# Extra TensorE products at the start of both attentions of a two-layer transformer kernel

## The chip, the cores and the metric

One core of one Trainium2 chip. The metric is the device time of one execution in microseconds (us), the median of several. The profile is one further execution, taken by the hardware profiler.

## The reference

Two transformer layers over one sequence of 2048 tokens with 128 channels, all in float32, each followed by a residual sum and a layer norm. The attentions are causal with 16 heads of 8 channels; layer 0 has rotary positions and 4 key/value heads, repeated for the 16 query heads. Layer 0's MLP is a GELU with 512 hidden units, layer 1's a gated SiLU and two further 512 x 512 GELU layers.

```python
q, k = _rope(q), _rope(k)
scores = jnp.einsum('bhtd,bhsd->bhts', q, k) / scale
scores = jnp.where(causal, scores, -jnp.inf)
probs = jax.nn.softmax(scores, axis=-1)
attn = jnp.einsum('bhts,bhsd->bhtd', probs, v)
x = _layernorm(x + attn_out, axis=-1)
x = _layernorm(x + ffn_out, axis=-1)
```

## The kernel before

The kernel is written for each engine by hand, with semaphores. Each engine has one queue of instructions, which it works through in order; the order around the change is written out in the lists STEPS, BLOCKS, START_DONE and DONE.

*Phases.* Layer 0: projections of four chunks of 512 tokens (`project`, L572 to L592), each query and key split into three bfloat16 parts and stored to device memory (`store_parts`, L340), from where the four heads of a quad are loaded as rows of Qn, Kn, Qr and Kr (L349). Then the attention, the output product and the MLP; layer 1 the same, with its projections between the MLP of layer 0 and the attention.

*The attention* runs over four quads g of four heads. A quad needs two things of TensorE:

- *Maximum blocks.* The softmax's row maxima come from products of their own. `max_block` makes one of the 72 blocks of a quad: for each pair of heads two products (L616) of 48 rows, at partitions 0 and 64, into a pair of PSUM banks of MX, and on the diagonal four more that add the mask (L622, from `tri`). VectorE reduces each block (`max_chunk`, L1075). There are BUFS = 2 pairs of banks, so block n waits until block n - 2 is reduced (s_red). After a chunk's blocks VectorE makes the negative maxima in three parts (L1080 to L1090), TensorE turns them (`max_rows`, L633), ScalarE copies them (L905) and a DMA puts them as three more rows beside the queries.
- *Steps.* A quad has NSTEP = 36 steps: one tile of 128 keys against a chunk of 512 queries, on the diagonal fewer queries. Step u makes the transposed scores of the four heads (`scores`, L651: 51 rows, heads alternately at partitions 0 and 64), into a ring of three banks ST; ScalarE takes the exponential (L928); on the diagonal GpSimd clears what is masked (L480); two steps later TensorE sums the values (`sums`, L672 on the diagonal, L680 elsewhere) in the bank OT.

`step` (L685) sets TensorE's order: scores of head 0, some maximum blocks, scores 1, half of the sums of step u - 2, scores 2, more blocks, scores 3, the other half. The first chunk has 3 steps, the next 7, then 11 and 15, so STEP0 = [0, 3, 10, 21]; CUT = STEP0[2] + TPC = 14. Blocks of the next quad are made between the steps of the one before, about two a step. The first quad of a layer has none before it: its first blocks (6 to 16; in layer 0 from 0) stand alone in `attention` (L724), and steps 0 to 13 then carry three or four blocks each (MAX_END[0] is 6, START_DONE[0] 17):

```python
CUT = STEP0[2] + TPC
for b in range(MAX_END[0] if L else 0, START_DONE[0]):
    max_block(L, 0, b)
steps(L, 0, 0, CUT, new=True)
```

START_DONE, the number of blocks done when step u begins, is 17, 20, 23, 27, 31, 34, 38, 42, 45, 48, 51, 54, 57, 60, 63 for u = 0 to 14. In layer 1 the blocks 0 to 5 are made within `mlp0_and_project`, between two projections.

Layer 0 waits ahead of its attention until keys and values of all four chunks are taken (s_uk, s_took). `ident16` and `tri` are bfloat16 tiles of 128 x 128 and 128 x 512; they are ready when s_c16 is 2.

Of the kernel before, what the change touches and what calls it, by code (L numbers as in the profile page):

```python
# [27 lines left out]
NC = T // CH  # L28
# [95 lines left out]
CUT = STEP0[2] + TPC  # L124
# [46 lines left out]
def program(nc, x_in, xT_in, pack, rows, cos, sin, out):  # L171
    with ExitStack() as ctx:
        def sb(name, shape, dt=F32):
            return ctx.enter_context(nc.sbuf_tensor(name, shape, dt))

        def psum(name, shape):
            return ctx.enter_context(nc.psum_tensor(name, shape, F32))

        def sem(name):
            return ctx.enter_context(nc.semaphore(name))  # L180
# [12 lines left out]
        ident16 = sb("ident16", [P, P], BF16)  # L193
        halves = sb("halves", [P, 2, 2 * P])
        tri = sb("tri", [P, 2, 2 * P], BF16)
# [41 lines left out]
        OT = psum("OT", [P, 512])  # L237
# [33 lines left out]
        s_took = sem("s_took")  # L271
# [49 lines left out]
        def q_src(c):  # L321

            return (Qn, c * CH) if c < NC - 1 else (Qr, 0)
# [104 lines left out]
        def _(pool):  # L428
# [41 lines left out]
            def clear_early(L, g, u):  # L470

                G = QUADS * L + g
                if not (L == 0 and g == 0 and u == DIAG[0]):
                    pool.wait_ge(s_tri, len(DIAG) * G + DIAG.index(u))

                pool.wait_ge(s_exp, FILL[L, g, u, 3] + 1)
                pool.tensor_tensor(waited[:, :], mhalf[:, :], mhalf[:, :], ALU.add)  # L477
                for _, _, col in STEPS[u][1]:
                    p = probs[:, u % SLOTS, :, col:col + P]
                    ins = pool.affine_select(out=p, in_=p, compare_op=ALU.is_ge, fill=0.0, base=0,  # L480
                                             pattern=[[0, 4], [1, P]], channel_multiplier=-1)
                ins.then_inc(s_tri, 1)
# [74 lines left out]
        def _(pe):  # L557
# [38 lines left out]
            def max_block(L, g, b):  # L596

                n = NMAX * (QUADS * L + g) + b
                c, i, a0, pairs, k, width = BLOCKS[b]
                Q, at = q_src(c)  # L600
                K = Kr if c == NC - 1 else Kn
                if b == 0 or BLOCKS[b - 1][0] != c:
                    if c == NC - 1:
                        pe.wait_ge(s_qr, 32 * (QUADS * L + g + 1))
                    else:
                        pe.wait_ge(s_n[c], 64 * (QUADS * L + g + 1))
                if c == NC - 1 and BLOCKS[b - 1][4] != k or b == MAX_END[2]:
                    pe.wait_ge(s_kr[k], 32 * (QUADS * L + g + 1))
                if n >= BUFS:
                    pe.wait_ge(s_red, n - BUFS + 1)  # L610
                for p in range(pairs):
                    a = a0 + p
                    dst = [MX[:, 2 * (n % BUFS) + h, p * width:(p + 1) * width] for h in range(2)]
                    for h in range(2):
                        rows = slice(ROWS * h, ROWS * h + MROW)
                        mm = pe.matmul(dst[h], Q[rows, a, at + i * P:at + (i + 1) * P],  # L616
                                       K[rows, a, k * CH:k * CH + width], start=True, stop=k < c)
                    if k == c:
                        for part, n0 in enumerate((0, P // 2)):
                            for h in range(2):  # L620
                                rows = slice(ROWS * h, ROWS * (h + 1))
                                mm = pe.matmul(dst[h][:, i * P + n0:(i + 1) * P], pick[part][rows, :],  # L622
                                               mask[part][rows, :], start=False, stop=part == 1)
                mm.then_inc(s_max, 1)

            def max_rows(L, g, c):
                n = NC * (QUADS * L + g) + c
                fill = FILL[L, g, "rows", c]
                pe.wait_ge(s_nmax, n + 1)
                if fill >= RING:  # L630
                    pe.wait_ge(s_exp, fill - RING + 1)
                for i in range(TPC):
                    mm = pe.matmul(ST[0:12, fill % RING, i * P:(i + 1) * P],  # L633
                                   nmax[:, c % 2, 4 * i:4 * i + 4, :].rearrange("p j k -> p (j k)"), ident16[:, :],
                                   start=True, stop=True)
                mm.then_inc(s_st, 1)

            def scores(L, g, u, j):
                G = QUADS * L + g
                fill = FILL[L, g, u, j]  # L640
                c, tiles = STEPS[u]
                Q, at = q_src(c)
                K = Kr if c == NC - 1 else Kn
                if u == STEP0[c] and j == 0:
                    pe.wait_ge(s_mq[c % 2], 64 * (2 * G + c // 2 + 1))
                if fill >= RING:
                    pe.wait_ge(s_exp, fill - RING + 1)
                bank = ST[:, fill % RING, :]
                p0 = ROWS * (j % 2)
                for tile, t0, col in tiles:  # L650
                    mm = pe.matmul(bank[:, col:col + CH - t0], K[p0:p0 + MROW + 3, j // 2, tile * P:(tile + 1) * P],  # L651
                                   Q[p0:p0 + MROW + 3, j // 2, at + t0:at + CH], start=True, stop=True)
                mm.then_inc(s_st, 1)
# [31 lines left out]
            def step(L, g, u, more, new):  # L685


                done = START_DONE if new else DONE
                rows_at = START_ROWS_AT if new else ROWS_AT
                first = 0 if u == TURN else done[u]  # L690
                count = done[u + 1] - first
                ahead = 1 if u >= TURN else 0

                def max_blocks(part):

                    if more or not ahead:
                        for b in range(first + (count * part + 1) // 2, first + (count * (part + 1) + 1) // 2):
                            max_block(L, g + ahead, b)

                def sums_before(part):  # L700

                    if u >= LAG:
                        sums(L, g, u - LAG, new, part)
                    elif not new:
                        sums(L, g - 1, NSTEP + u - LAG, False, part)

                scores(L, g, u, 0)
                max_blocks(0)
                scores(L, g, u, 1)
                sums_before(0)  # L710
                if u in rows_at and (more or not rows_at[u][0]):
                    max_rows(L, g + rows_at[u][0], rows_at[u][1])
                scores(L, g, u, 2)
                max_blocks(1)
                if not more and u >= OUT_STEP:
                    out_stages(L, u - OUT_STEP, EARLY)
                scores(L, g, u, 3)
                sums_before(1)

            def steps(L, g, first, end, more=True, new=False):  # L720
                for u in range(first, end):
                    step(L, g, u, more, new)

            def attention(L):  # L724
                for b in range(MAX_END[0] if L else 0, START_DONE[0]):
                    max_block(L, 0, b)
                    if b == MAX_END[0] + BUFS - 1:
                        max_rows(L, 0, 0)
                steps(L, 0, 0, CUT, new=True)
                for g in range(QUADS - 1):  # L730
                    steps(L, g, CUT, NSTEP)
                    steps(L, g + 1, 0, CUT)
                steps(L, QUADS - 1, CUT, NSTEP, more=False)
                for u in range(NSTEP - LAG, NSTEP):
                    for part in range(2):
                        sums(L, QUADS - 1, u, False, part)
# [40 lines left out]
            def last_tiles(L):  # L777

                for tile in range(EARLY, NT + 2):
                    out_stages(L, tile, NT, EARLY)  # L780
                    if tile == EARLY:
                        pe.wait_ge(s_exp, FILLED[L])
                    if tile - EARLY < NC - 1:
                        channels(2 * NC * L + tile - EARLY)
# [81 lines left out]
            for c in range(NC):  # L866
                project(0, c)
            pe.wait_ge(s_c16, 2)
            for L in range(2):
                pe.wait_ge(s_rk if L else s_uk, NC * (L + 1))  # L870
                pe.wait_ge(s_took, NC * (L + 1))
                attention(L)
                last_tiles(L)
                (mlp1 if L else mlp0_and_project)()
# [368 lines left out]
```

## Time and profile before

| | us |
|---|---|
| Median of three runs | 1075.91 |
| Lowest, highest | 1074.15, 1089.39 |
| The profiled execution | 1083.81 |
| Its span, first to last instruction | 1082.0 |
| TensorE (PE) busy | 978.3 |
| TensorE weight loads (PEld) busy | 396.4 |
| VectorE (DVE) busy | 775.7 |
| ScalarE (ACT) busy | 712.9 |
| GpSimd (POOL) busy | 166.5 |

The mean granted clock of TensorE over the span is 0.944 of full speed. Matmuls are pipelined and their ends are modelled, so a record of a product is longer than the time it takes in a row of such. The chain of work that ended last is TensorE for 63% of the span and VectorE for 25%.

### The profile page before, as it was taken

How to read it: one execution, taken by the hardware profiler on the slowest of the kernel's cores; microseconds unless marked ns; L12 is line 12 of the kernel's file. 1: busy time of each engine (PE TensorE's matmuls, PEld its weight loads, DVE VectorE, ACT ScalarE, POOL GpSimd, SP SyncE). 2: the span in 40 equal slices, each digit the busy share in tenths (PEclk: the TensorE clock that was granted, in tenths of full speed). 3: DMA queues.
4: the chain of work that ended last, by engine and by line, in shares of the span. 5: the costliest groups of instructions: out<-in, count | busy, mean ns of one | idle time of the engine just before them, and what ended most of it. 6: DMA issues, size and time to landing. Idle time of an engine off the chain costs nothing.

```text
span 1082.0 us, 22917 instructions
## 1 busy us (share of the span) xinstructions
PE 978.3 (90%) x8800; PEld 396.4 (37%) x8800; DVE 775.7 (72%) x1078; ACT 712.9 (66%) x1368; POOL 166.5 (15%) x323
## 2 busy tenths in 40 slices
PE   6488999999999999997688999999999999999996
PEld 3122333333233334464222332333333344445444
DVE  5988999989989963336999899899899833302202
ACT  2145888888988877743357889888888887322210
POOL 6311002112111311321100121112102212000000
PEclk9557999999999989997689999999999999999998
DMA  6650101001011000006300110110100000000000
GB/s 206 227 179 38 32 21 34 21 27 39 13 35 36 5 2 1 1 2 218 96 2 16 32 39 12 36 32 9 46 21 20 2 2 2 1 0 1 20 1 19
DMA packets 38039, 41.74 MB, mean 39 GB/s; under 512 B 4272, under 2 KB 36272, under 8 KB 37808
## 3 DMA queue, kind: packets, MB, share of 16 engines
q1 hardware_dynamic: 36080, 32.72, 9.7%
q10 hardware_dynamic: 1856, 7.61, 1.9%
q8 instruction: 69, 1.13, 0.4%
q14 instruction: 34, 0.28, 0.1%
HBM read 26.29 MB, written 13.63 MB: 37 GB/s over the span
## 4 chain that ended last, share of the span: by engine, by line
PE 63%; DVE 25%; issue 7%; ACT 2%; DMA 1%; SPq 1%; POOL 0%; DVEq 0%; POOLq 0%; ACTq 0%
DVE maxp L1075 20%; PE OT L680 16%; PE ST L651 13%; PE ST L862 10%; PE MX L616 6%; PE OT L672 5%; PE MX L799 2%; PE MX L622 2%; PE MX L748 2%; PE ST L813 1%; ACT work L928 1%; PE ST L851 1%; PE ST L572 1%; PE MX L767 1%; PE OT L791 1%
## 5 line engine op out<-in xcount | busy, mean ns | idle before, releaser
L928 ACT ACTIVATE work<-ST 128x512 f32<-128x512 f32 (+1 forms) x1152 | 593.3, 574 | 145.9 <-PE ST L651 135.5
L1075 DVE TENSOR_REDUCE maxp<-MX 128x2 f32<-128x1024 f32 (+2 forms) x576 | 633.0, 1159 | 44.2 <-PE MX L622 32.5
L680 PE MATMUL OT<-work,Vq 128*32 128x256 f32 x3072 | 249.3, 397 | 0.0
L616 PE MATMUL MX<-Kn,Qn 48*128 48x512 bf16 (+3 forms) x768 | 186.7, 377 | 46.2 <-DVE maxp L1075 38.6
L651 PE MATMUL ST<-Qn,Kn 51*128 51x512 bf16 (+3 forms) x768 | 216.1, 358 | 2.7 <-ACT work L928 2.5
L651 PE MATMUL ST<-Qr,Kr 51*128 51x512 bf16 (+3 forms) x512 | 146.8, 365 | 0.0
L616 PE MATMUL MX<-Kr,Qr 48*128 48x512 bf16 (+3 forms) x512 | 127.5, 367 | 16.7 <-DVE maxp L1075 16.7
L862 PE MATMUL ST<-work,W 128*128 128x512 f32 x256 | 110.2, 593 | 0.0
L651 PEld LDWEIGHTS ST<-Qn,Kn 51*128 51x128 bf16 x768 | 58.8, 96 | 133.8 <-ACT work L928 101.9
L680 PEld LDWEIGHTS OT<-work,Vq 128*32 128x32 f32 x3072 | 61.0, 109 | 105.4 <-issue 59.9
L672 PE MATMUL OT<-work,Vq 128*32 128x512 f32 (+3 forms) x1024 | 93.3, 461 | 1.9 <-POOL work L480 1.9
L477 POOL TENSOR_TENSOR waited<-mhalf 128x4 f32<-128x4 f32 x96 | 19.0, 198 | 477.8 <-ACT work L928 477.3
L622 PE MATMUL MX<-tri 64*128 64x128 bf16 (+1 forms) x1024 | 91.2, 214 | 0.0
L1102 DVE TENSOR_TENSOR Y<-MX,R 128x512 f32<-128x512 f32 x4 | 2.8, 689 | 116.7 <-PE MX L799 116.7
L480 POOL TENSOR_SCALAR_AFFINE_SELECT work<-work 128x512 f32<-128x512 f32 x128 | 79.7, 634 | 0.2 <-issue 0.2
L616 PEld LDWEIGHTS MX<-Kn,Qn 48*128 48x128 bf16 x768 | 46.5, 97 | 89.7 <-DVE maxp L1075 78.1
L622 PEld LDWEIGHTS MX<-tri 64*128 64x128 bf16 x1024 | 68.2, 100 | 21.1 <-issue 4.4
L862 PEld LDWEIGHTS ST<-work,W 128*128 128x128 f32 x256 | 48.7, 191 | 60.6 <-issue 60.6
L651 PEld LDWEIGHTS ST<-Qr,Kr 51*128 51x128 bf16 x512 | 36.1, 94 | 92.9 <-ACT work L928 59.8
L1128 DVE RECIPROCAL rden<-MX 128x16 f32<-128x16 f32 x32 | 8.2, 258 | 56.9 <-PE MX L748 56.8
L616 PEld LDWEIGHTS MX<-Kr,Qr 48*128 48x128 bf16 x512 | 29.4, 94 | 40.2 <-DVE maxp L1075 34.6
L984 ACT ACTIVATE work<-ST,W 128x512 f32<-128x512 f32 x16 | 11.0, 687 | 43.9 <-PE ST L862 43.9
(105 smaller groups left out, 646.1 us busy)
## 6 DMA issues: line engine op xcount, KB each, us to landing
Kr<-k_all SPq DMA_DIRECT2D x64, 96.0 KB, 2.4
Qn<-q_all SPq DMA_DIRECT2D x48, 96.0 KB, 2.3
Kn<-k_all SPq DMA_DIRECT2D x48, 96.0 KB, 2.4
W<-pack ACTq DMA_DIRECT2D x1, 3658.0 KB, 14.6
q_all<-O SPq DMA_DIRECT2D x8, 384.0 KB, 2.6
k_all<-O SPq DMA_DIRECT2D x8, 384.0 KB, 3.3
q_all<-O SPq DMA_DIRECT2D x8, 256.0 KB, 3.0
k_all<-O SPq DMA_DIRECT2D x8, 256.0 KB, 3.3
```

Of the source, the lines that this page charges most:

```text
L477: pool.tensor_tensor(waited[:, :], mhalf[:, :], mhalf[:, :], ALU.add)
L480: ins = pool.affine_select(out=p, in_=p, compare_op=ALU.is_ge, fill=0.0, base=0, pattern=[[0, 4], [1, P]], channel_multiplier=-1)
L616: mm = pe.matmul(dst[h], Q[rows, a, at + i * P:at + (i + 1) * P], K[rows, a, k * CH:k * CH + width], start=True, stop=k < c)
L622: mm = pe.matmul(dst[h][:, i * P + n0:(i + 1) * P], pick[part][rows, :], mask[part][rows, :], start=False, stop=part == 1)
L651: mm = pe.matmul(bank[:, col:col + CH - t0], K[p0:p0 + MROW + 3, j // 2, tile * P:(tile + 1) * P], Q[p0:p0 + MROW + 3, j // 2, at + t0:at ...
L672: mm = pe.matmul(OT[32 * j:32 * j + 32, t0:CH], Vq[:, tile, j, :], probs[:, u % SLOTS, j, col:col + CH - t0], start=(tile == 0), stop=(u i ...
L680: mm = pe.matmul(OT[32 * j:32 * j + 32, cols], Vq[:, tile, j, :], probs[:, u % SLOTS, j, cols], start=(tile == 0 and part == 0), stop=Fals ...
L748: mm = pe.transpose(MX[:, n % 2, g * P:(g + 1) * P], O[:, g, tile * P:(tile + 1) * P], w("ident"))
L799: mm = pe.matmul(MX[:, c % 2, i * P:(i + 1) * P], hid[:, slot, k, i * P:(i + 1) * P], w(weight, k, D), start=(k == 0), stop=(k == KH - 1))
L862: mm = pe.matmul(half[n % 2], w(weight, k, HID)[:, m * P:(m + 1) * P], hid[:, slot, k, :], start=(k == 0), stop=(k == KH - 1))
L928: act.activation(probs[:, u % SLOTS, j, 0:WIDTH[u]], ST[:, fill % RING, 0:WIDTH[u]], ACT.Exp).then_inc(s_exp, 1)
L1075: dve.reduce_max(maxp[:, c % 2, heads, k].rearrange("p (a h) -> p h a", h=2), MX[:, 2 * (b % BUFS):2 * (b % BUFS) + 2, 0:pairs * width].re ...
```

## The change

`scores` issues its products twice for the first quad of each layer in steps 0 to CUT - 1; the second set writes the same numbers to the same bank. A new function `keep_busy` issues products of `ident16` and `tri` into the bank OT, whose content nobody reads before the first sums overwrite it: two behind each maximum block in the loop of `attention`, and 28 ahead of layer 0, behind a wait until the values of chunks 0 to 2 are taken from PSUM (those of chunk 2 lay in OT).

```diff
@@ scores
-                for tile, t0, col in tiles:
+                for tile, t0, col in tiles * (2 if g == 0 and u < CUT else 1):
@@ between steps and attention
+            def keep_busy(count):
+
+                for _ in range(count):
+                    pe.matmul(OT[:, :], ident16[:, :], tri[:, :, :].rearrange("p a n -> p (a n)"), start=True, stop=True)
+
             def attention(L):
                 for b in range(MAX_END[0] if L else 0, START_DONE[0]):
                     max_block(L, 0, b)
+                    keep_busy(2)
                     if b == MAX_END[0] + BUFS - 1:
                         max_rows(L, 0, 0)
                 steps(L, 0, 0, CUT, new=True)
@@ the end of TensorE's program
             pe.wait_ge(s_c16, 2)
+            pe.wait_ge(s_took, NC - 1)
+            keep_busy(28)
             for L in range(2):
```

## Rows read from the trace of the kernel before

A row of windows reads: start:end and length in us, then busy us and number of instructions of PE, PEld, DVE, ACT and POOL, the granted clock, the DMA engines' busy share and GB/s. A row of a timeline reads: start us, us, engine, line, operation, output <- inputs, shapes, number of instructions merged.

**Rows 1.** The page: granted clock of TensorE in 40 slices of 27 us, in tenths.

```profile
PEclk9557999999999989997689999999999999999998
```

**Rows 2.** Windows of the two starts and after: time, each engine's busy us (x instructions), granted clock, DMA.

```profile
38.50:55.50 17.00, 9.95 (x70) 3.56 (x72) 16.44 (x21) 0.78 (x2) 2.09 (x5) 0.50 0.72 233
55.50:100.30 44.80, 38.63 (x272) 11.96 (x266) 38.65 (x44) 20.56 (x41) 4.72 (x12) 0.62 0.35 127
100.30:121.50 21.20, 17.51 (x176) 5.18 (x175) 21.20 (x19) 15.66 (x29) 1.13 (x3) 1.00 0.07 20
...
525.90:561.70 35.80, 30.19 (x218) 9.79 (x214) 31.73 (x38) 16.97 (x32) 2.93 (x7) 0.66 0.06 17
```

**Rows 3.** VectorE's waits, 38 to 101 us, then 515 to 562: total, times, longest, in us.

```profile
DVE maxp L1075 <- PE MX L616: 4.0, 5, 1.3
DVE maxp L1075 <- PE MX L622: 2.0, 3, 1.0
...
DVE maxp L1075 <- PE MX L622: 2.3, 3, 1.0
DVE maxp L1075 <- PE MX L616: 1.6, 2, 1.3
```

**Rows 4.** Timeline of TensorE, full clock: start us, us, what, [idle before <- releaser].

```profile
103.84 0.39 PE L616 MATMUL MX<-Kr,Qr 48*128 48x512 bf16 x2 [0.74 <-DVE maxp L1075]
...
105.39 0.60 PE L616 MATMUL MX<-Kr,Qr 48*128 48x512 bf16 x2
...
114.18 0.39 PE L616 MATMUL MX<-Kr,Qr 48*128 48x512 bf16 x2 [0.48 <-DVE maxp L1075]
...
115.31 0.58 PE L616 MATMUL MX<-Kr,Qr 48*128 48x512 bf16 x2
```

**Rows 5.** VectorE's timeline, half clock and diagonal blocks.

```profile
79.75 3.49 DVE L1075 TENSOR_REDUCE maxp<-MX 128x2 f32<-128x1024 f32 x3 [0.85 <-PE MX L616]
84.20 1.97 DVE L1075 TENSOR_REDUCE maxp<-MX 128x4 f32<-128x512 f32 x2 [0.96 <-PE MX L622]
...
121.94 2.14 DVE L1075 TENSOR_REDUCE maxp<-MX 128x4 f32<-128x1024 f32 x2 [0.43 <-PE MX L622]
```

**Rows 6.** Timeline, half clock: two products of one row group, back to back.

```profile
94.94 0.50 PE L651 MATMUL ST<-Qn,Kn 51*128 51x384 bf16 x1
...
95.24 0.31 PE L651 MATMUL ST<-Qn,Kn 51*128 51x128 bf16 x1
```

**Rows 7.** Timeline of layer 1's maximum blocks, full clock, then half.

```profile
519.22 0.39 PE L616 MATMUL MX<-Kn,Qn 48*128 48x512 bf16 x2 [0.74 <-DVE maxp L1075]
...
521.48 0.61 PE L616 MATMUL MX<-Kn,Qn 48*128 48x512 bf16 x2 [0.52 <-DVE maxp L1075]
```

**Rows 8.** Timeline where the 28 products come in.

```profile
27.68 1.05 PE L592 MATMUL MX<-W,XT 128*128 128x128 f32 x8
...
35.07 0.29 PE L616 MATMUL MX<-Kn,Qn 48*128 48x128 bf16 x2 [6.34 <-DVE V L1039]
...
38.50 5.90 DVE L1075 TENSOR_REDUCE maxp<-MX 128x4 f32<-128x512 f32 x6
```

**Rows 9.** Windows of 1.7 us of layer 0's start: where the clock rose and fell.

```profile
30.50:32.20 1.70, 0.00 (x0) 0.00 (x0) 1.67 (x3) 0.55 (x1) 1.12 (x1) 0.85 0.95 316
...
84.90:86.60 1.70, 1.70 (x19) 0.57 (x19) 1.23 (x1) 0.65 (x2) 0.00 (x0) 0.59 0.00 0
...
93.40:95.10 1.70, 1.70 (x13) 0.33 (x11) 1.70 (x2) 0.38 (x1) 0.53 (x2) 0.50 0.01 3
```

**Rows 10.** VectorE's timeline where layers 0 and 1 leave attention.

```profile
394.62 0.18 DVE L1090 TENSOR_TENSOR nmax<-mres,nmax 128x16 bf16<-128x16 f32 x1
...
417.46 0.26 DVE L1128 RECIPROCAL rden<-MX 128x16 f32<-128x16 f32 x1 [2.43 <-PE MX L748]
...
862.72 0.19 DVE L1090 TENSOR_TENSOR nmax<-mres,nmax 128x16 bf16<-128x16 f32 x1
...
879.61 0.26 DVE L1128 RECIPROCAL rden<-MX 128x16 f32<-128x16 f32 x1 [2.43 <-PE MX L748]
```

## The prediction

> **What bounds the kernel now.** I read the granted clock by slice first, then windows of the starts of the two attentions, then VectorE's waits there, then timelines. The clock line [rows 1] says where this change can act at all: TensorE has its full clock in nearly every slice, but not in slices 2 to 4 and 19 to 21. These are the starts of the two layers' attentions, where the added products stand. What ends last there is VectorE: in the maximum blocks of layer 0 (38.5 to 55.5 us) it is busy 16.44 of 17.00 us with the clock at half, 0.50, throughout; from 100.3 to 121.5 us, at full clock, 21.20 of 21.20 us. Between, from 55.5 to 100.3 us, it is busy 38.65 of 44.80 us, and the granted clock is 0.62, a mix of the two levels, 1.2 and 2.4 GHz; layer 1 has the same stretch with 31.73 of 35.80 us at 0.66 [rows 2]. So a faster TensorE is worth only the time that VectorE waits for it. Those waits add up to 4.0 + 2.0 = 6.0 us in layer 0 (eight waits) and 2.3 + 1.6 = 3.9 us in layer 1 (five) [rows 3]. 9.9 us is the most that a perfect clock could give back in these stretches, 0.9% of 1082. Whatever is saved there moves all later work forward by as much, since VectorE's reductions run without a gap behind it [rows 2].
>
> **What the change is.** It adds only TensorE work; no wait but one, no DMA and no instruction of another engine. 14 steps a layer have u < CUT (CUT is STEP0[2] + TPC = 10 + 4), so 14 and not 15 are doubled; they hold 16 tiles, times 4 heads: 64 more score products and 6656 x 4 = 26,624 more columns in each layer. keep_busy puts 17 x 2 = 34 products of 512 columns between layer 0's first blocks and 11 x 2 = 22 between layer 1's, and 28 ahead of layer 0.
>
> What 512 columns cost: a pair of a maximum block stands as 0.39 us at full clock and 0.61 at half [rows 7]; the difference is what halving the clock adds, 0.22 us, so 512 columns take 0.22 us at full clock and twice that, 0.43, at half (512 columns at 2.4 GHz are 0.213 us). The two halves of a maximum block use different row groups (partitions 0 and 64) and run together; a doubled product has its twin's rows and runs behind it.
>
> **The 28 ahead.** TensorE's projections end at 27.68 + 1.05 = 28.73 us; the added wait (values of chunk 2 taken) is met by then. Nothing is queued behind on TensorE but the first block at 35.07, which waited 6.34 us for VectorE [rows 8]. 28 x 0.213 = 6.0 us end at 34.7: all of it lies in that gap, cost nothing, if the clock holds. It fell between 30.5 and 32.2 us, when TensorE had done nothing since 28.73 [rows 9]; with products there it should not. If it fell all the same, 28 x 0.43 = 12 us would end at 40.8. VectorE starts to reduce only at 38.50 [rows 8], so at most some 2.7 us would be lost. I take 0, and keep 2.7 for the range.
>
> **Two products behind each first block.** VectorE takes one block per (521.48 - 519.22) / 2 = 1.13 us at either clock [rows 7]. At full clock TensorE needs 0.21 + 2 x 0.21 = 0.64 us of that: hidden. At half clock 0.43 + 0.85 = 1.28 us, 0.15 us more than VectorE: then TensorE would be the bound, at most 28 x 0.15 = 4.2 us over both layers if it never rose. I expect the full clock to hold for most of the stretch, as TensorE then works 0.64 of each 1.13 us, with all 128 rows in the added products, where before a pair of 0.21 stood alone; one fall costs a few tenths. Taken: 0.5 us lost in all. Its worth is that the steps start at full clock.
>
> **The doubled scores, at full clock.** The tight case is three blocks a step. From the block that waited at 114.18 to the next one of the same step, ready at 115.31 + 0.58 = 115.89, are 1.71 us; VectorE needs it two blocks after 114.18, at 2.26 [rows 4]. Between lie one pair of scores that are doubled: + 2 x 0.213 makes 2.14 us, 0.12 below 2.26: still hidden, barely. Behind a diagonal step the sums are longer: 103.84 to 105.39 + 0.60 is 2.15 us [rows 4], with the doubles 2.58, 0.32 late. Six of the 14 steps follow so (u = 2, 3, 4, 9, 10, 11): up to 1.9 us a layer; where four blocks stand in a step VectorE has more to chew, so I take 1.2. From both sides: 0 if the row groups overlap better, 3 us a layer if the 0.12 us does not cover the rest.
>
> The Trainium skill (TensorE: Matmul & The Clock Gate, Part 3: Packing small matmuls - row/col tiling) says that a weight load overlaps running products only when its row group differs; a twin would then show its load. This trace disagrees: two products of one row group start 0.30 us apart at half clock, no more than the 384 columns of the first (0.32) need, so the load was hidden [rows 6]. By the rule each twin would cost some 0.1 us more, and both 0.2 per half step, 2.34 against 2.26 us.
>
> **What it gives back.** VectorE's waits of 9.9 us [rows 3]. Not all go: at full clock a wait of 0.43 us remains at the small diagonal blocks, where at half clock it was 0.96 [rows 5]. I leave 0.7 us a layer standing: 9.9 - 1.4 = 8.5 gained. Sum: -8.5 + 2 x 1.2 + 0.5 = -5.6, say -6 us. What is late next is VectorE itself, at 1.13 us a block.
>
> **Against which time.** The profiled execution took 1083.81 us (span 1082.0 and 1.81 around it), 7.9 above the median of 1075.91. A good part of that is chance: layer 0 goes from its last maximum (394.62) to the sixth tile's reciprocal (417.46) in 22.84 us, layer 1 over the same work (862.72 to 879.61) in 16.89 [rows 10]; slice 15 of the clock line is low, its counterpart 32 is not [rows 1]. That is 5.95 us for one fall of the clock in a place that the change does not touch. The starts, though, look alike in both layers, so I take them as they are for the median run: 1075.9 - 6 = 1070. Within 2% is about what a measurement of this kernel can tell from no change, and that is 1054.4 to 1097.4.
>
> **Rivals.**
> *The clock still swings, nothing gained.* In the steps of before the level rose near 86 us, with TensorE recorded busy through all of 84.9 to 86.6, and by 93.4 it was back at half [rows 9]. If it goes on like this with the doubles, each spell at half costs + 2 x 0.43 = 0.85 us more per step than before, as TensorE is the bound there (waits of 0.85 and 0.96 us [rows 5]). With u = 0 to 9 of both layers, 20 steps, in question and the whole forecast gain of 6 us: a step that stays at half gives up about 0.4 (its share of 8.5) and pays 0.85; five such steps cancel it: 1076, range 1073 to 1079. For it: swings are there; against: the doubles fill just the pauses. The Trainium skill (the same page, A second HAM failure mode: psum-queue depth-cycling) describes a clock that swings because TensorE idles briefly between groups of products; this trace has such a swing, up near 86 us and down by 93.4 [rows 9].
> *TensorE stays at half clock and pays for every twin: slower.* One mechanism, in steps 0 to 9: after the 28 and the block products the clock falls at step 0, and the 51-row products do not raise it. From six steps on it costs more than it brings. At 13 of 20 steps: -6 + 13 x 1.25 = +10, 1086; at all 20, with 4.2 for the blocks, + 23: 1099. For it: from 55.5 to 100.3 TensorE stands as busy 38.63 of 44.80 us and yet had only 0.62 [rows 2]. Against: both layers do rise to full clock in this stretch without any help.
> *All hidden, best case.* No residue of twins: -8.5, and the late fall of the clock absent more often: 1063 to 1067.
>
> **Chances.** Forecast (1066 to 1073) 0.52; swings, no gain 0.23; slower 0.15; best case 0.10. The range 1063 to 1081 leaves out the upper part of the slower case and the tails. Over 2% faster needs 21.5 us, twice what VectorE waits at all: 0.03. Over 2% slower needs nearly all steps at half: 0.05. Within 2%: 0.92.
>
> **What would show it.** Granted clock 1.00 from 28 to about 100 us and 0.9 or more from 515 to 560. VectorE's waits for L616 and L622 down from 6.0 to about 2 us, and 3.9 to about 2. First maximum still at 38.5 us; a start near 41 means that the 28 ran at half clock. VectorE's unbroken row of reductions that began at 100.30 should begin by 95 to 97. Wrong, if windows between 55 and 95 us show 0.50 while TensorE is busy all through: then the twins are on the path.

## The result: 1091.79 us, slower by 1.1%, and the profile after

Twenty runs of the changed kernel have a median of 1091.79 us (1083.66 to 1095.8), those of the kernel before 1075.89 (1074.12 to 1089.39). The ratio is 1.0113, with an interval of 1.0089 to 1.0138. The forecast was 1070, with a range up to 1081: the change loses where a gain was forecast; it stays within 2%, as 0.92 of the chances said. The profiled execution took 1092.26 us, its span is 1090.4. Executions more than 1.5% above their kernel's fastest are left out of all ratios: four of e7's twelve below, its profiled one among them, so that e7 has no landmarks, and three each of e9's and e10's; with these three counted, the means of e9 and e10 equal that of the kernel before within 0.1%.

Granted clock of the changed kernel in 40 slices, from its page, beside [rows 1]:

```profile
PEclk9976999999999999997869999999999999999998
```

The clock did rise: slices 2 to 4 read 9, 7, 6 where they read 5, 5, 7 before, and the mean went from 0.944 to 0.961. TensorE was at half clock for some 36 us less (2 x 0.056 x 1082 = 121 us before, 2 x 0.039 x 1090.4 = 85 after), and yet the kernel took longer. Windows of the same stretches as [rows 2]:

```profile
38.50:55.50 17.00, 14.01 (x84) 3.94 (x86) 16.01 (x20) 0.68 (x2) 2.10 (x5) 0.90 0.71 231
55.50:100.30 44.80, 40.55 (x282) 14.11 (x282) 34.69 (x41) 18.33 (x36) 2.94 (x7) 0.66 0.35 127
100.30:121.50 21.20, 18.96 (x168) 6.36 (x162) 19.84 (x18) 12.92 (x24) 2.93 (x7) 1.00 0.00 1
525.90:561.70 35.80, 31.55 (x216) 10.27 (x217) 28.35 (x30) 15.27 (x28) 2.95 (x7) 0.71 0.07 20
```

In the block stretch the clock is 0.90 instead of 0.50, and VectorE does no more than before: 16.01 of 17.00 us. From 55.5 to 100.3 us VectorE is busy 34.69 us, where it was 38.65, though the clock is a little better, 0.66 against 0.62; TensorE's records now fill 40.55 of 44.80 us. VectorE's waits in layer 0's steps and, over 515 to 570 us, in layer 1's (totals, times, longest), beside [rows 3]:

```profile
DVE maxp L1083 <- PE MX L622: 5.9, 5, 1.8
DVE maxp L1083 <- PE MX L616: 4.4, 4, 1.9
...
DVE maxp L1083 <- PE MX L622: 5.0, 3, 1.8
DVE maxp L1083 <- PE MX L616: 3.5, 3, 1.7
```

10.3 us against 6.0 in layer 0 (0.8 of it still in the blocks), and 8.5 against 3.9 in layer 1: the waits that should have gone grew. VectorE's timeline shows them one by one, beside [rows 5]:

```profile
76.37 4.62 DVE L1083 TENSOR_REDUCE maxp<-MX 128x2 f32<-128x1024 f32 x4 [1.87 <-PE MX L616]
81.67 3.64 DVE L1083 TENSOR_REDUCE maxp<-MX 128x2 f32<-128x1024 f32 x3 [0.68 <-PE MX L616]
86.97 1.97 DVE L1083 TENSOR_REDUCE maxp<-MX 128x4 f32<-128x512 f32 x2 [1.66 <-PE MX L622]
...
96.54 0.20 DVE L1088 TENSOR_REDUCE mx<-maxp 128x16 f32<-128x48 f32 x1
...
111.25 3.49 DVE L1083 TENSOR_REDUCE maxp<-MX 128x2 f32<-128x1024 f32 x3 [0.41 <-PE MX L616]
```

The waits of 0.85 and 0.96 us are now 0.68 and 1.66, the one ahead of them is 1.87 (0.66 before), and even at full clock (111.25 us) one of 0.41 us stands where VectorE ran without a gap before. The third combination of maxima, at 90.93 us before, comes at 96.54.

What the products ahead of the steps did, from TensorE's timeline, beside [rows 7, 8]:

```profile
28.40 6.20 PE L727 MATMUL OT<-tri,ident 128*128 128x512 bf16 x28
34.72 0.23 PE L616 MATMUL MX<-Kn,Qn 48*128 48x128 bf16 x2
...
40.70 0.50 PE L616 MATMUL MX<-Kn,Qn 48*128 48x384 bf16 x2
...
41.29 1.04 PE L727 MATMUL OT<-tri,ident 128*128 128x512 bf16 x2
...
43.27 0.39 PE L616 MATMUL MX<-Kn,Qn 48*128 48x512 bf16 x2
...
43.68 0.60 PE L727 MATMUL OT<-tri,ident 128*128 128x512 bf16 x2
```

The 28 run from 28.40 to 34.60 us at full clock, in the old pause. Then TensorE waited 2.37 us for the first reduction, until 39.13, and the clock was at half from 39 to 42.5 us: a block and its two products took 40.70 to 41.29 + 1.04 = 1.63 us there, and 43.27 to 43.68 + 0.60 = 1.01 a little later, at full clock. The windows that show where the clock fell and came back, beside [rows 9]:

```profile
59.00:61.00 2.00, 1.56 (x16) 0.68 (x14) 2.00 (x3) 1.90 (x4) 0.14 (x1) 1.00 0.40 134
61.00:63.00 2.00, 1.25 (x11) 0.66 (x12) 1.83 (x7) 0.86 (x2) 0.65 (x2) 0.98 0.00 0
63.00:65.00 2.00, 2.00 (x14) 1.02 (x13) 2.00 (x3) 1.18 (x2) 0.00 (x0) 0.50 0.00 1
...
85.00:87.00 2.00, 2.00 (x24) 1.09 (x22) 0.34 (x2) 0.62 (x2) 0.00 (x0) 0.50 0.00 0
...
99.00:101.00 2.00, 2.00 (x19) 0.78 (x19) 1.84 (x2) 1.30 (x3) 0.41 (x2) 0.63 0.00 1
101.00:103.00 2.00, 2.00 (x24) 0.96 (x22) 1.65 (x3) 1.19 (x2) 0.37 (x1) 1.00 0.01 4
```

It held from 42.5 to 63 us and fell as the steps began, when TensorE was recorded busy 1.25 of 2.00 us. From 63 to 81 us it swung. From 81 to 100 us it was at half while TensorE's records fill the time (a record is longer than the time its product takes, so they do not show an array without pauses), and it rose only near 100, as in the kernel before.

### The profile page after: what moved, and what is told of

Read it like the earlier page. It is cut to its first block, busy times and chain, and to the rows that moved or that the text cites. A ratio compares the mean times of both kernels' runs of the same rounds, so it can differ in the third digit from the quotient of the medians.

```text
span 1090.4 us, 23341 instructions
## 1 busy us (share of the span) xinstructions
PE 1009.3 (93%) x9012; PEld 408.2 (37%) x9012; DVE 776.5 (71%) x1078; ACT 713.4 (65%) x1368; POOL 167.1 (15%) x323
## 4 chain that ended last, share of the span: by engine, by line
PE 66%; DVE 22%; issue 7%; ACT 2%; DMA 1%; SPq 1%; POOL 0%; DVEq 0%; POOLq 0%; ACTq 0%
DVE maxp L1083 18%; PE OT L680 16%; PE ST L651 14%; PE ST L868 10%; PE MX L616 7%; PE OT L672 5%; PE MX L622 2%; PE MX L805 2%; PE MX L754 2%; PE ST L819 1%; ACT work L936 1%; PE ST L857 1%; PE ST L572 1%; PE MX L773 1%; PE OT L797 1%
## 5 line engine op out<-in xcount | busy, mean ns | idle before, releaser
L651 PE MATMUL ST<-Qn,Kn 51*128 51x512 bf16 (+3 forms) x896 | 238.1, 360 | 2.8 <-ACT work L936 2.5
L616 PE MATMUL MX<-Kn,Qn 48*128 48x512 bf16 (+3 forms) x768 | 184.2, 361 | 30.4 <-DVE maxp L1083 28.7
L616 PE MATMUL MX<-Kr,Qr 48*128 48x512 bf16 (+3 forms) x512 | 132.6, 369 | 10.8 <-DVE maxp L1083 10.6
L651 PEld LDWEIGHTS ST<-Qn,Kn 51*128 51x128 bf16 x896 | 66.6, 97 | 140.4 <-ACT work L936 98.3
L680 PEld LDWEIGHTS OT<-work,Vq 128*32 128x32 f32 x3072 | 60.9, 108 | 106.4 <-issue 60.5
L651 PEld LDWEIGHTS ST<-Qr,Kr 51*128 51x128 bf16 x512 | 36.1, 93 | 92.7 <-ACT work L936 59.9
L672 PEld LDWEIGHTS OT<-work,Vq 128*32 128x32 f32 x1024 | 23.9, 110 | 42.4 <-issue 37.3
```

The source lines that it names most:

```text
L672: mm = pe.matmul(OT[32 * j:32 * j + 32, t0:CH], Vq[:, tile, j, :], probs[:, u % SLOTS, j, col:col + CH - t0], start=(tile == 0), stop=(u i ...
L680: mm = pe.matmul(OT[32 * j:32 * j + 32, cols], Vq[:, tile, j, :], probs[:, u % SLOTS, j, cols], start=(tile == 0 and part == 0), stop=Fals ...
```

## The experiments

A *twin* is the second issue of a score product; a *filler* is a product of `ident16` and `tri`, 128 rows and 512 columns, in a twin's place. Landmarks from VectorE's timelines: the combinations of maxima (the reduction of maxp to mx) after the second, third and fourth chunk's blocks of a layer's first quad. "2 to 3" is the time from the second to the third, which holds most of steps 1 to 6, "3 to 4" that to the fourth, steps 7 to 17. All times in us; the ratio is that of the runs beside the kernel before on the same chip, and the clock the mean of the profiled execution. The expectations name times for a kernel before at 1076 us; beside these kernels its median lay between 1076.6 and 1083.8, so the ratio is what compares, not the medians.

| kernel | median | ratio, interval | clock | layer 0: 2 to 3, 3 to 4 | layer 1: 2 to 3, 3 to 4 |
|---|---|---|---|---|---|
| before | 1075.89 | | 0.944 | 30.0, 36.6 | 29.5, 35.0 |
| the change | 1091.79 | 1.0113, 1.0089 to 1.0138 | 0.961 | 35.1, 37.1 | 34.4, 38.3 |
| e1, no twins | 1082.87 | 1.0035, 0.9998 to 1.0071 | 0.973 | 29.8, 36.1 | 29.3, 35.0 |
| e2, twins only | 1093.25 | 1.0119, 1.0065 to 1.0173 | 0.940 | 35.6, 37.1 | 34.8, 37.5 |
| e3, fillers for twins | 1085.21 | 1.0057, 1.0023 to 1.0090 | 0.990 | 29.4, 40.2 | 29.2, 40.2 |
| e4, twins in quad 1 | 1090.28 | 1.0096, 1.0062 to 1.0131 | 0.950 | 30.1, 36.1 | 30.1, 36.6 |
| e5, fillers to step 6 | 1080.92 | 1.0000, 0.9966 to 1.0034 | 0.987 | 29.4, 35.0 | 29.2, 35.0 |
| e6, half of them | 1082.96 | 1.0016, 0.9979 to 1.0053 | 0.972 | 28.0, 36.7 | 31.3, 36.1 |
| e7, twins to step 6 | 1093.44 | 1.0088, 1.0048 to 1.0129 | | | |
| e8, 32-column fillers | 1082.38 | 1.0030, 0.9995 to 1.0065 | 0.991 | 28.7, 39.2 | 28.7, 39.2 |
| e9, last pause filled | 1080.23 | 0.9967, 0.9921 to 1.0013 | 0.956 | 29.4, 35.0 | 29.4, 35.0 |
| e10, projection pause | 1080.26 | 0.9960, 0.9914 to 1.0006 | 0.938 | 30.0, 36.6 | 31.5, 40.2 |
| e11, both pauses | 1076.86 | 0.9953, 0.9918 to 0.9988 | 0.952 | 30.1, 36.1 | 31.1, 35.0 |
| e12, fillers, both pauses | 1072.98 | 0.9943, 0.9907 to 0.9978 | 0.996 | 29.4, 35.0 | 29.2, 35.0 |

The code of layer 0's start is that of the kernel before in e4, e9, e10 and e11 too, and there "2 to 3" came out between 29.4 and 30.1 and "3 to 4" between 35.0 and 36.6: differences of that size between two kernels say nothing.

**e1, the change without the doubled scores.**

```diff
-                for tile, t0, col in tiles * (2 if g == 0 and u < CUT else 1):
+                for tile, t0, col in tiles:
```

> The change without the doubled scores: the 28 products and the two behind each first block stay. Theory A (the doubled scores cost the time, at half clock on TensorE's path): near the kernel before, 1072 to 1077 us; VectorE's waits in the steps (55 to 101 us) stay at about 6 us, clock full from 43 to about 62 us. Theory B (the added products between the blocks, or a clock upset by them, cost it): half or more of the 16 us remains, 1083 or more.

The landmarks are those of the kernel before within half a microsecond, waits included (3.9 + 2.8 = 6.7 us from 38 to 101). The median of 1082.87 missed both the 1072 to 1077 of theory A and, barely, the 1083 of B; beside the runs of the kernel before on the same chip the ratio can't be told from 1, while the change's can. Theory A stands, by the landmarks: the 28 and the block products are not the loss. Neither are they a gain. The profiled execution was the fastest of the twelve (1074.13 us); the other eleven took 1081.8 to 1088.9 at lower mean clocks (0.955 to 0.965 against 0.973), and no profile shows where.

**e2, only the doubled scores.**

```diff
                     max_block(L, 0, b)
-                    keep_busy(2)
...
-            pe.wait_ge(s_took, NC - 1)
-            keep_busy(28)
```

> Only the doubled scores, no other added product. Theory A: the whole loss, 1088 to 1095 us, waits of VectorE in layer 0's steps near 11 us against 6.0. Theory B: under 1083.

The whole loss is there, 1.0119, and the landmarks are within a microsecond of those of the change. VectorE's waits, 38 to 101 us:

```profile
DVE maxp L1083 <- PE MX L622: 5.7, 5, 1.8
DVE maxp L1083 <- PE MX L616: 4.5, 4, 1.9
```

10.2 us, as after the change. That the clock had been full up to the steps made little difference to what the steps cost (35.1 and 34.4 us in the change, 35.6 and 34.8 here).

**e3, a product of 128 rows in place of each twin.**

```diff
+                if g == 0 and u < CUT:
+                    pe.matmul(bank, ident16[:, :], tri[:, :, :].rearrange("p a n -> p (a n)"), start=True, stop=True)
                 for tile, t0, col in tiles:
```

> The change with each twin replaced by one product of 128 rows and 512 columns (the identity with the mask tile) into the same bank ahead of the real scores, so the same columns and more rows. If what the twins lack to keep TensorE's clock is rows, the granted clock is 1.00 in the steps from 56 to 100 us and the time is 1066 to 1074. If the clock falls as with the twins, TensorE pays 0.43 us for each at half clock and cannot overlap them with the other row group: 1092 to 1105.

Half of this came. Windows of layer 0's steps:

```profile
56.00:100.00 44.00, 41.14 (x308) 14.11 (x310) 39.18 (x44) 22.03 (x42) 5.07 (x12) 1.00 0.35 127
100.00:130.00 30.00, 30.00 (x282) 9.78 (x274) 26.20 (x24) 21.18 (x38) 0.78 (x2) 1.00 0.05 17
```

The clock is 1.00 in the steps, in both layers, where it was 0.62 and 0.66. The time was expected at 1066 to 1074 for that case and is 1085.21. From the second to the third combination the full clock brings 0.6 and 0.2 us against the kernel before, no more than that code's own spread; from the third to the fourth the fillers cost 3.6 and 5.2 us, at full clock. So the belief in a gain of 8.5 us fell here, and with it that products of this kind hide at full clock.

**e4, the doubled scores at full clock.**

```diff
-                for tile, t0, col in tiles:
+                for tile, t0, col in tiles * (2 if g == 1 and u < CUT else 1):
```

> The kernel before with the doubled scores moved to quad 1 of each layer (same 14 steps), where the granted clock was 1.00 throughout and a half step holds one block. Theory A with my size of a twin at full clock (0.21 us per half step of 1.13, since the two row groups overlap): 14 x 2 x 0.21 = 5.9 us a layer, 1086 to 1090 in all. If the twins do not overlap at all (0.43 per half step): near 1100. If they hide behind VectorE: 1076.

Quad 1 from its first combination to quad 2's, VectorE's timeline of this kernel, then of the kernel before:

```profile
135.83 0.18 DVE L1080 TENSOR_REDUCE mx<-maxp 128x16 f32<-128x16 f32 x1
...
229.39 0.18 DVE L1080 TENSOR_REDUCE mx<-maxp 128x16 f32<-128x16 f32 x1
```

```profile
136.52 0.18 DVE L1080 TENSOR_REDUCE mx<-maxp 128x16 f32<-128x16 f32 x1
...
225.25 0.18 DVE L1080 TENSOR_REDUCE mx<-maxp 128x16 f32<-128x16 f32 x1
```

93.56 us against 88.73: 14 steps of twins cost 4.8 us at full clock, 0.17 us per half step against 0.21 expected. That is less than one product of 512 columns for two twins, so they ran in part beside the other row group or in pauses of TensorE; the runs do not tell these apart. So twins cost time at full clock too, in a quad where a half step holds one block.

**e5 and e6, fillers in steps 0 to 6 only, and half of those.**

```diff
-                if g == 0 and u < CUT:
+                if g == 0 and u < 7:                    (e5)
+                if g == 0 and u < 7 and j % 2 == 0:     (e6)
```

> The 128-row fillers of the run before, only in steps 0 to 6 (the 28 and the block products stay). Theory: a full clock is worth little by itself, and what the fillers cost at full clock lies in steps 7 to 13, where a step holds three blocks (from the second to the third combination of maxima 40.1 us with fillers in all 14 steps, 36.6 and 34.9 before). So that stretch comes back to 35 to 36 us and the time to 1074 to 1079. Rival: the clock falls once the fillers end, 1080 or more.

> As the kernel with fillers in steps 0 to 6, but only one in each half step (heads 0 and 2). If the clock still holds, the steps get VectorE's pace: from the first to the second combination 28 us against 29.4, total 1072 to 1076. If it falls, as with the twins, waits of 0.6 us and more come back there: 1078 or more.

e5's windows of layer 0's steps:

```profile
56.00:100.00 44.00, 38.13 (x316) 13.41 (x312) 40.16 (x45) 22.02 (x42) 5.07 (x12) 1.00 0.35 127
100.00:130.00 30.00, 25.74 (x308) 9.20 (x302) 27.91 (x31) 22.40 (x43) 1.56 (x4) 1.00 0.09 27
```

The cost in steps 7 to 13 is gone (35.0 us in both layers) and the clock stays at full after the fillers end, so e3's 3.6 to 5.2 us were the fillers of those steps. The median of 1080.92 is above the 1074 to 1079 expected, though the clock did not fall in these steps. The ratio is 1.0000 at a mean clock of 0.987: some 90 us less at half clock (28 against 121 in the two profiles; some 75 by the mean clocks of all runs, 0.984 against 0.949) bought nothing that the runs show. e6 tells what a full clock is worth without so many fillers: in layer 0, where the mean clock was 0.88 from 62 to 90 us, 28.0 us against 30.0; in layer 1 it fell to 0.73 from 522 to 554 us, and the same stretch took 31.3. The clock fell, then, and the median of 1082.96 is what was expected for that; the ratio, 1.0016, can't be told from 1.

**e7, the doubled scores in steps 0 to 6 only.**

```diff
-                for tile, t0, col in tiles * (2 if g == 0 and u < CUT else 1):
+                for tile, t0, col in tiles * (2 if g == 0 and u < 7 else 1):
```

> The change with the doubled scores in steps 0 to 6 only. Theory (a twin costs where TensorE is the bound at half clock, some 0.85 us a step): about 5 us a layer remain between the first and the second combination (35.0 against 30.0 us), nearly the whole loss: 1084 to 1090. Rival (the loss comes from steps 7 to 13 as well): under 1082.

1.0088 against 1.0113 for all 14 steps, with intervals that overlap: by these, most of the loss is in the first seven steps, and the rival's case (under 1082) did not come. The median of 1093.44 is above the 1084 to 1090 expected.

**e8, fillers of 128 rows and 32 output columns.**

```diff
-                    pe.matmul(bank, ident16[:, :], ...
+                    pe.matmul(bank[0:32, :], ident16[:, 0:32], ...
```

> The 128-row fillers in all 14 steps, but with 32 output columns instead of 128: the same rows and the same 512 columns of the moving operand, a quarter of the array. If the rows alone hold the clock, 1.00 from 56 to 130 us and 1083 to 1087 as with the full ones. If the used part of the array matters, the clock falls in the steps and the time is 1092 or more.

The clock was 1.00 from 56 to 130 us, as with the full fillers. The median of 1082.38 is just under the 1083 to 1087 expected. So what sets the fillers apart from the twins is not the output columns. They still differ from twins in their 128 rows, in that nothing of the other row group runs beside them, in their contents (identity and mask instead of keys and queries), and in columns (56 x 512 = 28,672 a layer, against 26,624); which of these holds the clock was not tried, so why the twins left it at half stays open. The change's own losses in the first part (35.1 us) are not here (28.7).

**e9, e10 and e11, products in TensorE's pauses instead, none in the starts.**

```diff
@@ max_rows
+                if g == QUADS - 1 and c == NC - 1:      (e9, e11)
+                    pe.wait_ge(s_exp, fill - RING + 1)
+                    for _ in range(6):
+                        pe.matmul(ST[:, fill % RING, :], ident16[:, :], ...
                 pe.wait_ge(s_nmax, n + 1)
@@ mlp0_and_project
+                    if step == NC + 1:                  (e10, e11)
+                        pe.wait_ge(s_xt, 2 * NC - 1)
+                        keep_busy(16)
...
+                        pe.wait_ge(s_xt, 2 * NC)
                         for b in range(MAX_END[0]):
                             max_block(1, 0, b)
+                            keep_busy(2)
```

> The kernel before with six 128-row products in the one pause of TensorE at the end of each attention (it waits 1.27 us for the maxima of the last chunk, at 393.59 us in the profile of before), none in the starts. Theory: the pause is what lets the clock fall there in some executions (half clock from 397 to 410 us, 5.95 us longer), so the executions of 1080 to 1090 us go and the median comes to 1074 to 1076; the products lie in the pause and cost nothing. Rival: the fall comes from the work after it, and the spread stays as it is.

> The kernel before with 16 such products where TensorE waits 3.8 us ahead of layer 1's third projection (493.2 to 497.0 us), and two behind each of layer 1's first six maximum blocks; none in the starts. TensorE is on the path in the projections, which took 1.92 us at half clock against 1.02. If a full clock pays only where TensorE is the bound, this gives 3 to 4 us: 1072 to 1074. Rival: the queue of stores and loads ends last there, and nothing moves.

> Both together: 1071 to 1073 if both hold, and fewer executions above 1078 than before.

e9's pause, TensorE's timeline (L632 are the six products, L638 the turn of the maxima that waited before):

```profile
390.91 0.64 PE L685 MATMUL OT<-work,Vq 128*32 128x256 f32 x8
391.71 1.24 PE L632 MATMUL ST<-tri,ident 128*128 128x512 bf16 x5 [0.16 <-ACT work L933]
392.88 0.39 PE L638 MATMUL ST<-ident,nmax 128*12 128x128 bf16 x4
```

They lie in the pause. In the profiled executions the stretch of [rows 10] took over 21 us in four of twenty cases with the pause open (one layer each of before, e5, e6 and e10; 16.9 us in the rest) and 16.9 in all six with it filled (e9, e11, e12), too few to show an effect. Five of e9's twelve runs still took 1087 to 1091 us, no profile shows where, so the expected narrowing did not come, and 0.9967 includes 1.

e9's profiled execution also shows what a full clock in the starts is worth. Its starts are those of the kernel before, with the clock at half in much of the steps:

```profile
66.00:68.00 2.00, 2.00 (x11) 0.20 (x8) 1.94 (x2) 0.38 (x1) 0.65 (x2) 0.50 0.04 11
...
82.00:84.00 2.00, 2.00 (x30) 1.48 (x26) 1.01 (x2) 0.60 (x1) 0.00 (x0) 0.50 0.80 341
```

Yet the two stretches took 29.4 and 35.0 us in both layers, what e5 took at 1.00 throughout (29.4 and 35.0, 29.2 and 35.0).

e10 did at its place what was expected, though its median of 1080.26 missed 1072 to 1074. TensorE's timeline there, then the same products of the kernel before:

```profile
493.29 3.40 PE L727 MATMUL OT<-tri,ident 128*128 128x512 bf16 x15
...
497.54 1.02 PE L572 MATMUL ST<-XT,W 128*128 128x512 f32 x2
498.40 1.02 PE L583 MATMUL ST<-XT,W 128*128 128x512 f32 x2
```

```profile
497.92 1.92 PE L572 MATMUL ST<-XT,W 128*128 128x512 f32 x2
...
499.63 1.92 PE L583 MATMUL ST<-XT,W 128*128 128x512 f32 x2
```

A pair of projections is 1.02 us instead of 1.92. From the last reciprocal of layer 0 to layer 1's second combination the kernel takes 71.8 us, where the one before takes 76.3 (454.94 to 531.20): 4.5 us gained. Part of that is chance: e4 and e9, with the old code there, took 74.6 and 75.0, and e1, whose clock stayed high there without the products, 72.3; the three kernels with the products (e10, e11, e12) all took 71.6 to 71.8. In this execution the clock then fell within layer 1's steps 7 to 13, and the third to fourth combination took 40.2 us instead of 35.0, with no twin or filler in it: with the clock at 0.79 from 558 to 598 us, lost clock is dear there. The total, 0.9960, includes 1. With both pauses filled, e11, it is 0.9953, clear of 1; its median of 1076.86 is above the 1071 to 1073 expected, but four of twelve runs are above 1078 (18 of 29 of the kernel before beside it), and none above 1081.

**e12, fillers to step 6, block products, the 28, and both pauses.**

> The 28, the block products and the 128-row fillers in steps 0 to 6 (no twins), with both gap fills: the clock full nearly everywhere. From the executions so far: that kernel without the gap fills took 1077.2 us of span with half clock for 10 us at the end of layer 1's attention (3.4 us long) and 2.7 us more in the projections than with their gap filled. So 1070 to 1074 us, below both kernels, if the fillers cost no more than before and nothing falls. Rival: as full clock in the starts gave nothing, it stays with the kernel before, 1075 to 1078.

1072.98 us, a ratio of 0.9943 with an interval of 0.9907 to 0.9978: faster than both kernels. Its clock by slices:

```profile
PEclk9999999999999999999999999999999999999998
```

Eight of twelve runs lie from 1071.8 to 1075.6, with mean clocks of 0.991 to 0.996, and the median is in the range expected. Half a per cent is what a clock that is full nearly everywhere is worth here, net of the products that keep it, and e11 has a ratio within e12's interval at a mean clock of 0.952. In the profiles nothing of it comes from the starts: e12's span is 6.9 us under e5's (1070.3 against 1077.2), 4.4 of them a fall at the end of layer 1's attention that e5 had, and 2.9 the projections; against e9 (1072.8) it gains 3.4 in the projections and loses 1.0 up to quad 1's first combination in layer 0 (135.49 against 134.48).

## Why the prediction was wrong, point by point

- *VectorE bounds the starts, and its waits of 9.9 us are all there is to win*: right that VectorE sets the pace: no kernel here got more than some 2 us out of any one stretch of steps. But the waits were not all to be won by a better clock, as the point on 8.5 us shows.
- *The 28 cost nothing*: right; they ended at 34.60 us at full clock (34.7 forecast), and the first reduction came at 38.40.
- *Two products behind each block*: right in size. A spell of 3.5 us at half clock came near 40 us, two waits of VectorE together 0.8 us (0.5 forecast in all); then the clock held to 63 us. Its worth, that the steps start at full clock, came to nothing: e1 has it and gains nothing.
- *The doubled scores, at full clock*: this is the step that failed, in its title. It priced the twins at full clock in all 14 steps, and the clock was at half for most of the time in steps 1 to 7 (a mean of 0.62 between the second and the third combination, 0.64 in layer 1). There a twin costs what the slower rival said, 0.85 us a step: the waits went from 6.0 to 10.3 us and the second to third combination, six steps, from 30.0 to 35.1 (29.5 to 34.4), 5 us a layer, 10 of the 12 to 16 us. Of the rest, 3.3 us are layer 1's third to fourth combination (38.3 against 35.0), where the clock fell once more, to 0.79 from 576 to 584 us. e2 shows that it is the twins, e7 that the first seven steps hold most of it, and e3, e5 and e8 that it is the clock: a filler has at least a twin's columns, and with the clock full in the same steps those 5 us are not paid (twins themselves at full clock in these steps were not tried). The prediction's own sign of being wrong came, windows at 0.50 with TensorE recorded busy all through, from 83 to 99 us.
- *1.2 us a layer for twins at full clock*: too small as well. The margin of 0.12 us was read from one half step; with twins at full clock VectorE waited 0.41 us at 111.25 and again at 115.14, e4 measured 4.8 us for 14 steps in a quad that has two blocks a step, and fillers in steps 7 to 13 cost 3.6 to 5.2 us in e3.
- *It gives back 8.5 us*: too large. Waits were counted as if a faster TensorE removed them one for one. At full clock e3 and e5 gained 0.2 to 0.6 us over the stretch of steps 1 to 6, and e6 at most 2.0, in one layer. VectorE's waits were still 4.0 and 3.3 us in e5, perhaps because what keeps the clock takes TensorE's time; e9 had 4.0 and 4.0 at half clock with nothing added. A full clock with nothing added was not tried.
- *The profiled execution was long by chance*: right; falls in that place come and go between kernels that share its code. After the change the same stretch at the end of layer 0's attention took 16.9 us (400.78 to 417.67), not 22.84 [rows 10]; of the 14.3 us that the change costs between the two profiles without that fall (1090.4 against 1082.0 - 5.95), 6.2 are in layer 0's start and 8.0 in layer 1's.
- *The rivals*: the slower one came in time, with 15% given to it: "TensorE stays at half clock and pays for every twin", + 10 at 13 of 20 steps. The clock itself swung as in the other rival, which gave almost no loss for it. The prediction's argument for the slower one, that TensorE was recorded busy 38.63 of 44.80 us at a clock of 0.62 [rows 2], was the row that should have weighed most: records full at half clock had not raised the clock for long, so more of the same kind of product was weak ground. The rule on the clock that swings (the Trainium skill, TensorE: Matmul & The Clock Gate, A second HAM failure mode: psum-queue depth-cycling) agrees with the fall at 63 us, where TensorE paused between groups; the stretch from 81 to 100 us went another way, at half clock with TensorE recorded busy throughout. By the rule on weight loads (the Trainium skill, the same page, Part 3: Packing small matmuls - row/col tiling) a twin, in the row group of its score, would show its load. TensorE's timeline of the change has a score and its twin at full clock, beside a single one:

```profile
111.26 0.37 PE L651 MATMUL ST<-Qn,Kn 51*128 51x512 bf16 x1
...
112.76 0.59 PE L651 MATMUL ST<-Qn,Kn 51*128 51x512 bf16 x2
```

The two start 0.59 - 0.37 = 0.22 us apart, what their 512 columns take, so the load was hidden, and the measurement decides against the rule here.

## What to carry to other kernels

Ask what a faster clock would release before spending work on it: in this kernel's starts VectorE set the pace, and 75 to 90 us less at half clock gave nothing, while filling two pauses ahead of stages that TensorE bounds was worth half a per cent. Work added to hold a clock must be priced at the lower clock too, since it is on the path just when it fails; put it in pauses in front of a wait that ends later than it does. And test whether the added products do hold the clock before doubling what is already there. Compare a gain with the spread of unchanged code, too: one profile of the kernel before made the filled projection pause look worth 4.5 us, two others 2.8 and 3.2.

## What the runs showed of the hardware

TensorE stayed at half clock from 81 to 100 us while its records filled the time with 51-row score products, 48-row maximum products and float32 sums. In layer 0's first blocks it was at 0.50 from 38.5 to 55.5 us in the kernel before; with two 128-row products behind each block it rose at 42.5 us. With one 128-row product of 512 columns per score, even one that fills only 32 output columns, it did not fall in steps 0 to 13 of either layer; with a 51-row twin of each score it did.

The time of an execution followed its clock only within one kernel: in the changed one 1083.66 us at 0.974 and 1095.8 at 0.955, which is 12.1 us for some 42 us more at half clock; e5 and the kernel before have executions of 1076 us at 0.989 and at 0.952.
